# A mixture-of-experts layer: from all eight experts on every token to the two chosen ones, in gathered tiles

### What does this kernel compute?

```python
x = _layernorm(x + _L0_attn_ref(x, ...))     # 16 heads of 8, relative positions
x = _layernorm(x + _L0_ffn_ref(x, ...))
x = _layernorm(x + _L1_attn_ref(x, ...))     # 8 query heads of 128, one key/value head
x = _layernorm(x + _L1_ffn_ref(x, ...))

def _moe_forward(x, Wg, W1, W2, W3):         # W1, W3: 8 x 352 x 128, W2: 8 x 128 x 352
    xt = x.reshape(-1, D)                    # 4096 x 128 here
    scores = softmax(xt @ Wg.T)
    w, idx = jax.lax.top_k(scores, TOPK)
    w = w / (w.sum(axis=-1, keepdims=True) + 1e-20)
    cw = jnp.zeros((T, E)).at[jnp.arange(T)[:, None], idx].add(w)
    h = silu(einsum('td,ehd->teh', xt, W1)) * einsum('td,ehd->teh', xt, W3)
    out = einsum('teh,edh->ted', h, W2)
    return einsum('te,ted->td', cw, out).reshape(B, S, D)
```

### Which lines change?

- The router finds, for each token and each of its two experts, a row number: experts have regions in a DRAM buffer, and a row is the expert's region plus the count of earlier tokens that chose it (a product with a triangular and an all-ones bfloat16 table, then eleven small VectorE operations). GpSimd scatters the token's x3 row there, eight indirect DMAs of 128 rows per batch.
- Batches 0 to 6 are one group (63 tiles of 128 rows), batch 7 another (15 tiles). The number of tiles is that of the worst case, the expert of each tile and its rows are computed on the chip ("meta"), and read into registers on TensorE's and SyncE's queues.
- A tile is loaded (12 buffers, SyncE), transposed, multiplied with the expert's W1 and W3 (352 columns, tokens as stationary operand), run through silu and product, transposed in three blocks, multiplied with W2 and stored to the same rows. The 63 tiles use the psa banks, one set for all; the 15 alternate between psa and psb.
- Then GpSimd gathers both rows of each token back (64 indirect DMAs of 128 rows for eight batches), VectorE weights and adds them, layer norm, and the output is stored.
- Order: the 63 tiles stand behind the attention of batch 7 in TensorE's queue (b4 a1 b121 a191, where b are the 127 layer-1 steps of batch 7); gathers of all batches and the 15 tiles follow.
- Attention of layer 1 for batch 7 uses two score banks and one bank for transposes, as for the other batches, not four and two. Several buffers share storage, some steps are cut finer, and the order strings of the turns are new.

The diff, cut to its core (router ranks, meta and the zero fill of the buffers, about 60 lines, left out):

```diff
+LN_PARTS = 3
 U1 = H1 * TT
+GROUPS = [list(range(NB - 1)), [NB - 1]]
+CAP = [N * len(g) for g in GROUPS]
+TILES = [2 * c // P + E - 1 for c in CAP]
+FIRST_TILE = [sum(TILES[:g]) for g in range(len(GROUPS))]
+NTILE = sum(TILES)
+END_TILE = [f + n for f, n in zip(FIRST_TILE, TILES)]
+ROWS = [(E - 1) * c + P * k for c, k in zip(CAP, TILES)]
+GROUP_OF = [g for g, bs in enumerate(GROUPS) for _ in bs]
+BASES = len(GROUPS) * E
+SLOTS = 11
+META = 14
+XT_BUFS, YT_BUFS, LEAD = 12, 4, 10
+HP1 = P * len(KT)
+FOUND = 8
+WE = 2 * HF + P * len(KT)
...
+TENSOR_LAST = """
+    b4 a1 b121 a191"""
+TENSOR_TAIL = """
+    b48"""
...
+POOL_LAST = """
+    a1 b127 a186"""
+POOL_TAIL = """
+    a4 b7 a8 b9 a8 b9 a8 b9 a8 b14 a26"""
...
+        def tiles(g):
+            first, end = FIRST_TILE[g], END_TILE[g]
+            steps = [("mmeta", 0), ("mxin", first), ("mxin", first + 1)]
+            for n in range(first, end + 2):
+                for kind, m in (("mhid", n), ("mturn", n - 1), ("mdown", n - 2)):
+                    if first <= m < end:
+                        steps.append((kind, m))
+            return [(g, step) for step in steps]
...
+        def combine(g):
+            steps = []
+            for b in GROUPS[g]:
+                steps += [("mgather", (b, t)) for t in range(TT)] + [("mln1", (b, i)) for i in LN] + [("mout", b)]
+            return [(g, step) for step in steps]
...
+            interleave(tiles(0), [(NB - 1, s) for s in steps_b], step_m, step_b, last)
+            interleave(combine(0) + combine(1), tiles(1), step_m, step_m, tail)
...
+        def expert_banks(n):
+            return psb if n >= FIRST_TILE[-1] and n % 2 else psa
+        def bank_turn(n):
+            return n - (2 if n >= FIRST_TILE[-1] + 2 else 1)
...
+            def load(g, n):
+                if n >= XT_BUFS:
+                    sp.wait_ge(mT_mm, n - XT_BUFS + 1)
+                at = sp.value_load(where[0:1, 1, n:n + 1], min_val=0, max_val=ROWS[g] - P)
+                sp.dma_start(xt[:, n % XT_BUFS, :], sent[g][bass.ds(at, P)]).then_inc(xt_in[n % XT_BUFS], 16)
+                return at
+            def store(g, n, at):
+                sp.wait_ge(yt_ready, n + 1)
+                sp.dma_start(sent[g][bass.ds(at, P)], yt[:, n % YT_BUFS, :]).then_inc(made_out[n % YT_BUFS], 16)
+            for g, bs in enumerate(GROUPS):
+                sp.wait_ge(sent_in[g], 16 * 2 * TT * len(bs))
+                sp.wait_ge(where_ready, g + 1)
+                at = {}
+                for n in range(FIRST_TILE[g], END_TILE[g] + LEAD):
+                    if n < END_TILE[g]:
+                        at[n] = load(g, n)
+                    if n - LEAD in at:
+                        store(g, n - LEAD, at.pop(n - LEAD))
...
+                if kind == "slot" and i == 2:
+                    g = GROUP_OF[b]
+                    pool.wait_ge(zeroed, 16 * sum(-(-r * C // (P * 2 * N)) for r in ROWS))
+                    pool.wait_ge(rows_ready, 2 * (b + 1))
+                    for k in range(2):
+                        for t in range(TT):
+                            pool.indirect_dma_start(sent[g], bass.IndirectOffsetOnAxis(ap=rows[:, b, k, t:t + 1], axis=0),
+                                                    x3[:, b, t, :], None).then_inc(sent_in[g], 16)
...
+                if kind == "mhid":
+                    pool.wait_ge(hs_ready, i + 1)
+                    pool.wait_ge(up_ev, i + 1)
+                    if i >= 2:
+                        pool.wait_ge(gT_mm, i - 1)
+                    pool.tensor_tensor(gg[:, i % 2, 0:HF], hs[:, i % 2, :], up[:, i % 2, 0:HF], ALU.mult).then_inc(g_ready, 1)
...
+                if kind == "mgather":
+                    b, t = i
+                    if b == GROUPS[g][0] and t == 0:
+                        for k in range(YT_BUFS):
+                            pool.wait_ge(made_out[k], 16 * ((END_TILE[g] + YT_BUFS - 1 - k) // YT_BUFS))
+                    u = TT * b + t
+                    if u >= FOUND:
+                        pool.wait_ge(summed, 2 * (u - FOUND + 1))
+                    for k in range(2):
+                        pool.indirect_dma_start(found[:, u % FOUND, k, :], None, sent[g],
+                                                bass.IndirectOffsetOnAxis(ap=rows[:, b, k, t:t + 1], axis=0)).then_inc(found_in[u % FOUND], 16)
...
+            def expert_of(n):
+                at[n] = pe.value_load(where[0:1, 0, n:n + 1], min_val=0, max_val=WE * (E - 1))
+            def turn_rows(n, bank):
+                pe.wait_ge(xt_in[n % XT_BUFS], 16 * (n // XT_BUFS + 1))
+                return pe.transpose(bank[:, HF:HF + P], xt[:, n % XT_BUFS, :], ident[:]).then_inc(mT_mm, 1)
+            def step_m(g, kind, i):
+                if kind == "mmeta":
+                    pe.wait_ge(where_ready, g + 1)
+                    expert_of(FIRST_TILE[g])
+                if kind == "mxin":
+                    turn_rows(i, psa[:, i - FIRST_TILE[g]])
+                if kind == "mhid":
+                    if i < FIRST_TILE[g] + 2:
+                        pe.wait_ge(mT_ev, 2 * g + 2)
+                    else:
+                        pe.wait_ge(up_ev, i - 1)
+                    for w, free in enumerate((hs_ready, up_ev)):
+                        if bank_turn(i) >= 0:
+                            pe.wait_ge(free, bank_turn(i) + 1)
+                        ins = pe.matmul(expert_banks(i)[:, w, 0:HF], up[:, i % 2, HF:HF + P], we_sb[:, bass.ds(at[i] + HF * w, HF)],
+                                        start=True, stop=True).then_inc(up_mm, 1)
+                    if i + 2 < END_TILE[g]:
+                        turn_rows(i + 2, expert_banks(i)[:, 1])
+                    if i + 1 < END_TILE[g]:
+                        expert_of(i + 1)
+                if kind == "mturn":
+                    pe.wait_ge(g_ready, i + 1)
+                    if i == FIRST_TILE[g]:
+                        pe.wait_ge(gg_zero, 2 * g + 2)
+                    if bank_turn(i) >= 0:
+                        pe.wait_ge(gT_ev, bank_turn(i) + 1)
+                    for k in range(len(KT)):
+                        ins = pe.transpose(expert_banks(i)[:, TB, P * k:P * (k + 1)], gg[:, i % 2, P * k:P * (k + 1)], ident[:])
+                    ins.then_inc(gT_mm, 1)
+                if kind == "mdown":
+                    e = at.pop(i)
+                    pe.wait_ge(gT_ev, i + 1)
+                    if bank_turn(i) >= 0:
+                        pe.wait_ge(yt_ready, bank_turn(i) + 1)
+                    for k, (k0, kn) in enumerate(KT):
+                        ins = pe.matmul(expert_banks(i)[:, XB, 0:P], gT[0:kn, i % 2, P * k:P * (k + 1)],
+                                        we_sb[0:kn, bass.ds(e + 2 * HF + P * k, C)],
+                                        start=(k == 0), stop=(k == len(KT) - 1))
+                    ins.then_inc(y_mm, 1)
...
+            def step_m(g, kind, i):
+                if kind == "mxin":
+                    act.wait_ge(mT_mm, i + 1)
+                    act.activation(up[:, i % 2, HF:HF + P], psa[:, i - FIRST_TILE[g], HF:HF + P], ACT.Copy).then_inc(mT_ev, 1)
+                if kind == "mhid":
+                    act.wait_ge(up_mm, 2 * i + 1)
                     if i >= 2:
-                        act.wait_ge(hT_ready, units(b, NH, i - 1))
-                    act.activation(ups[0:kn, i % 2, :], psb[0:kn, (2 * i + 1) % 3, :], ACT.Copy, scale=0.5).then_inc(up_ev, 1)
-
-            run_turns(act, step_a, step_b, SCALAR_ORDER)
+                        act.wait_ge(hs_ready, i - 1)
+                    act.activation(th[:, i % 2, :], expert_banks(i)[:, 0, 0:HF], ACT.Tanh, scale=0.5).then_inc(tanh_done, 1)
+                    act.wait_ge(up_mm, 2 * i + 2)
+                    if i >= 2:
+                        act.wait_ge(g_ready, i - 1)
+                    if i + 2 < END_TILE[g]:
+                        act.wait_ge(mT_mm, i + 3)
+                        act.activation(up[:, i % 2, :], expert_banks(i)[:, 1, 0:HF + P], ACT.Copy).then_inc(up_ev, 1)
+                    else:
+                        act.activation(up[:, i % 2, 0:HF], expert_banks(i)[:, 1, 0:HF], ACT.Copy).then_inc(up_ev, 1)
+                if kind == "mturn":
+                    act.wait_ge(gT_mm, i + 1)
+                    if i >= 2:
+                        act.wait_ge(y_mm, i - 1)
+                    act.activation(gT[:, i % 2, :], expert_banks(i)[:, TB, 0:HP1], ACT.Copy).then_inc(gT_ev, 1)
+                if kind == "mout":
+                    act.wait_ge(y_ready, TT * (i + 1))
+                    act.dma_start(out[i:i + 1].rearrange("b (t p) c -> p (b t) c", p=P), y).then_inc(y_free, 16)
...
+                if kind == "mhid":
+                    dve.wait_ge(tanh_done, i + 1)
                     if i >= 2:
-                        dve.wait_ge(hT_ready, units(b, NH, i - 1))
-                    dve.scalar_tensor_tensor(hs[0:kn, i % 2, :], th[0:kn, i % 3, :], 1.0, psb[0:kn, (2 * i) % 3, :],
```

(100 more changed lines are left out.)

360 lines of the change are left out of this document (203 added, 157 removed).

### What did one profiled run look like?

How to read it: one execution, slowest core, us unless ns; L and a number is a source line. 1 busy time by engine, 2 the same in 40 slices (tenths; PEclk the granted TensorE clock), 3 DMA queues, 4 the chain that set the end, 5 groups by cost and what they waited for, 6 DMA issues and landing times. The chain is left out here.

```text
span 1906.1 us, 35901 instructions
## 1 busy us (share of the span) xinstructions
PE 1735.0 (91%) x12400; PEld 1172.2 (61%) x12400; DVE 1319.2 (69%) x3402; ACT 1026.4 (54%) x2875; POOL 721.9 (38%) x807
## 2 busy tenths in 40 slices
PE   4967999989998899989999899998999989998988
PEld 3544775657665575656756577565765657565755
DVE  4966776687766777668775787758876677766433
ACT  1643855458453584527744386544855358453833
POOL 2632335432354333443344333444325433342033
PEclk7987999999899999999999999899989999999989
DMA  6102000020001100020000200002000110000000
GB/s 151 48 1 56 1 2 1 9 54 2 1 1 37 26 2 1 1 57 6 1 1 1 61 1 2 1 1 62 1 2 1 27 30 2 1 1 7 1 1 6
DMA packets 29204, 31.89 MB, mean 17 GB/s; under 512 B 2528, under 2 KB 26080, under 8 KB 28768
## 3 DMA queue, kind: packets, MB, share of 16 engines
q1 hardware_dynamic: 29024, 29.60, 6.4%
HBM read 21.20 MB, written 8.39 MB: 16 GB/s over the span
## 5 line engine op out<-in xcount | busy, mean ns | idle before, releaser
L418 POOL TENSOR_TENSOR pwin<-prob,second_sb 128x288 f32<-128x288 f32 (+1 forms) x256 | 199.8, 780 | 657.2 <-ACT prob L762 657.2
L762 ACT ACTIVATE prob<-psa,negmax 128x128 f32<-128x128 f32 (+1 forms) x480 | 249.4, 524 | 200.9 <-DVE negmax L934 198.9
L468 POOL TENSOR_TENSOR q<-p1T,ups 128x512 f32<-128x512 f32 (+1 forms) x192 | 251.7, 1314 | 262.3 <-ACT ups L879 180.8
L511 PE MATMUL psa<-first_sb,prob 128*128 128x128 f32 x1200 | 227.0, 288 | 5.1 <-ACT prob L762 1.7
L1158 DVE SCALAR_TENSOR_TENSOR p1T<-p,psb 128x512 f32<-128x512 f32 (+1 forms) x192 | 130.9, 682 | 131.7 <-ACT p L873 116.5
L523 PE MATMUL psa<-probT,vp 128*32 128x128 f32 x2560 | 196.8, 285 | 21.6 <-DVE probT L996 16.5
L743 PEld LDWEIGHTS psb<-w_sb,q 128*128 128x128 f32 (+1 forms) x1536 | 184.2, 191 | 50.4 <-issue 36.0
L930 DVE TENSOR_TENSOR psa<-psa,corr 128x256 f32<-128x256 f32 (+1 forms) x240 | 109.5, 456 | 149.8 <-PE psa L495 143.0
L728 PE MATMUL psb<-yT,w_sb 128*128 128x512 f32 (+1 forms) x384 | 208.2, 625 | 0.0
L511 PEld LDWEIGHTS psa<-first_sb,prob 128*128 128x128 f32 x1200 | 142.2, 144 | 102.2 <-issue 62.4
L732 PE MATMUL psb<-yT,w_sb 128*128 128x512 f32 (+1 forms) x384 | 201.4, 606 | 3.2 <-DVE p1T L1158 2.9
(11 more groups left out here) (181 smaller groups left out, 2903.3 us busy)
## 6 DMA issues: line engine op xcount, KB each, us to landing
qk_parts<-parts SPq DMA_DIRECT2D x16, 384.0 KB, 2.6
qs<-qk_parts SPq DMA_DIRECT2D x96, 64.0 KB
ks<-qk_parts SPq DMA_DIRECT2D x96, 64.0 KB
w_sb<-in_w SPq DMA_DIRECT2D x2, 1408.0 KB, 15.9
x_sb<-in_x SPq DMA_DIRECT2D x8, 256.0 KB, 3.2
out<-y SPq DMA_DIRECT2D x8, 256.0 KB, 2.5
w_sb<-in_w SPq DMA_DIRECT2D x2, 512.0 KB, 19.5
wq_sb<-in_wq SPq DMA_DIRECT2D x1, 512.0 KB, 7.1
```

Source lines behind the costliest of these rows:

```text
L418: pool.tensor_tensor(pwin[:, p % 2, :, w0:WG, :], prob[:, p % 2, :, n - (WG - w0) * R:n].rearrange("p h (w r) -> p h w r", r=R), near[:, w ...
L468: pool.tensor_tensor(hT[0:kn, e % 2, k, :], hs[0:kn, i % 2, :], ups[0:kn, i % 2, :], ALU.mult).then_inc(hT_ready, 1)
L511: ins = pe.transpose(turned_at(b, par)[:, P * j:P * j + P], prob[:, p % 2, par, P * j:P * j + P], ident[:])
L762: act.activation(prob[:, p % 2, par, 0:n], scores_at(b, p)[:, par, 0:n], ACT.Exp, bias=negmax[:, p, par:par + 1], accum_out=rowsum[:, t, h ...
```

### How long did it take before?

| | before |
|---|---|
| profiled execution, its own time | 1907.96 us |
| its span | 1906.1 us |
| TensorE busy | 1735.0 us (91%) |
| VectorE busy | 1319.2 us (69%) |
| ScalarE busy | 1026.4 us (54%) |
| GpSimd busy | 721.9 us (38%) |
| mean granted TensorE clock | 0.958 of full speed |
| HBM read and written | 21.20 and 8.39 MB |

### What happened to the run time?

Run time went up by 5.3%.

The changed kernel took 2014.1 us (median of four runs, 2007.28 to 2019.34) against 1913.9 us before: 5.3% slower, ratio 1.0529, 95% interval 1.0467 to 1.0591. The profiled execution took 2007.28 us, its span is 2005.5 us.

A forecast was written before the change was run, and what follows sets the result against it. TensorE was taken to bound the stretch that the change thins, busy 232 of 250 us. The terms 1911 - 400 - 71 + 183 + 6 + 92 gave 1721 us; 1715 us was predicted, range 1630 to 1810.

The forecast's parts named there:

- the forecast took off 471: Expert time removed from the old kernel: 400 us over seven turns and 71 us of batch 7's own experts.
- Of 63 us I count 57: Seven turns: of 63 us of expert products per batch, 57 come off, giving a 169 us turn and 400 us saved.
- Forecast 2.9 us each and 183 us: 63 tiles after batch 7's attention: 2.6 us each on TensorE, 2.9 with reading the expert number, adding 183 us.
- Small scatters hide in turns: GpSimd's scatters of token rows: claimed to be hidden within the turns, with no time added to the sum.
- The rival that I named, at 1990 us: Non-overlapping tiles at 5.4 us, gathers 2.5 us each, turns 175 us: about 1990 us; slower by over 1% given 0.04.
- Forecast 92 us: Tail after the 63 tiles: 80 us of gathers beside 15 tiles, 12 for first transfers and last norm.
- a pick between 24 and 160 us: 64 closing gathers on GpSimd: bounds 0.37 and 2.5 us each, 24 to 160 us in all; 80 taken.
- Forecast 6 us more for two banks fewer: Batch 7's layer-1 attention: losing two banks adds 6 us.

### Why was the prediction wrong?

**The main cause.** The change takes 63 us of TensorE's work out of each of seven turns, 440 us in all, and the turns get only 144 us shorter (226.1 to 205.5 us each); what it puts at the end, where no layer runs beside it, is 162 us of tiles and 144 us of gathers, sums and norms, in place of 78 us. A turn could not shrink with TensorE's load, although TensorE was busy 94% of it, because not far below it stands the chain of layer 0 from engine to engine. Run by itself in the old order, with all of layer 1 left out, layer 0 takes 200 us per batch, and 190 with the clock kept up. With the experts alone left out of the old kernel a turn still takes 214 us; with their products kept on TensorE and nothing else of them, 224 us. In a turn 63 us of products were worth 10 us, and in the whole kernel all the experts' work on all engines was worth 163 us (1920.8 to 1757.4 us), where the forecast took off 471.

**"Of 63 us I count 57."** This is the step that failed. I had read that TensorE is the tightest engine (232 of 250 us) and that the experts fill its waits, and then took off nearly all of the filler's time, for a turn of 169 us. Both readings were right, and the second forbids the sum: work that fills waits gives its time back only where there was no wait. Measured, of 63 us came back 20.6. Taking the experts out of the old order gives only 12 of them, 2 us in layer 0's attention and the others between two batches. The remaining 8 come from the rest of the change (new order, finer steps), which was not tried by itself. The turns were 256 us longer than the sum had them, out of a miss of 299 us.

**The clock.** Between two batches TensorE, busy 27 of 48 us, has a granted clock of 0.57, between its levels of 1.2 and 2.4 GHz; with experts beside that stretch it was 1.00. The Trainium skill ("TensorE: Matmul & The Clock Gate", What's actually happening) says that the array falls to 1.2 GHz when it idles and comes back under load; the trace agrees. It is the smaller part: with 25 us of needless products there, the clock was 1.00, the stretch 44 us, the mean turn 204.6 us and the kernel 2002 us. Some of those products stood in the chain's way, so the clock's own price lies between these 4 us and the 11 by which TensorE's work there is longer (27 us, and 16 without the needless ones at full clock).

**The tiles.** Forecast 2.9 us each and 183 us; measured 2.29 us and 162 us, with TensorE in front, as forecast. The forecast had 2.6 us of products and transposes and added 0.3 for reading the expert's number into a register, which cost TensorE nothing that shows; the four transposes took 0.11 us each and not 0.18. On the other side 18 us lie at the two ends of the tiles. "Small scatters hide in turns" was wrong for the last batch: its eight scatters stand in GpSimd's queue before the first tile product, and TensorE waits 8 us for it. The rival that I named, at 1990 us, had tiles that do not overlap (5.4 us each) and gathers of 2.5 us. Neither happened, and it too had turns of 175 us; that the measured time lies near it is chance.

**The closing stretch.** Forecast 92 us, measured 144. The gathers took what I gave them, 80 us, or 64 times 1.25 us; that was luck, a pick between 24 and 160 us without a row that priced them. Left out was that they share GpSimd's queue with 15 tile products, eight norms and the waits of both. GpSimd stood still 20 us before tile products and 12 us before norms. With the gathers moved ahead of the norms this stretch was 7 us shorter, and the whole kernel, at 2011 us, not measurably faster. The record of a gather is its issue alone: the Trainium skill ("Perfetto Trace Analysis", DMA Instruction — SWDGE (GPSIMD)) says that the profile's end of such a DMA is the end of descriptor generation, not of the transfer. The trace agrees: of the last gather of one batch the record ends at 1963.65 us, and VectorE, which waits for its rows, starts at 1965.26 us.

**Batch 7's attention.** Forecast 6 us more for two banks fewer, measured 15 us more up to the first tile. Of these 9 are in the attention up to its output projection; the rest is router and ranks, behind which the tiles stand in TensorE's queue.

### What carries over to other kernels?

Before time is taken off for work that leaves a busy engine, ask what that engine would do in its place: if another chain runs through all engines beside it, the stretch cannot become shorter than that chain alone. Two runs of copies with work left out put bounds on such a change, and no table of busy shares does. Leaving out the other layers measures the floor (200 us here, under a turn of 226). Leaving out all the work that is to be made cheaper measures the most that can be won in that order (163 us here, where 400 were hoped for in the turns alone).

The floor belongs to the order and the buffers, not to the mathematics. In the copy with layer 0 alone the first batch, with four score banks and two pairs under way, took 133 us, and every later one, with two banks and one pair, some 200. A wider ring beside layer 1, which uses the other four banks, was not tried; but the chain is where a next change has to start.

Work that fills waits is nearly free where it is, and costs its full time when it is gathered at the end, so less work in a worse place can be slower. By the forecast's own prices the products of the 78 tiles are 146 us against 500 for the old ones, and with their transposes 202. The first 63 tiles alone took 162 us, as much as all experts on all batches had been worth where they stood.

### What did the runs show of the hardware?

An indirect DMA of 128 rows of 512 bytes takes GpSimd 1.25 us from start to start (0.95 us in the record), and mostly 1.40 us behind the first of a row of eight. Scatters have 1.26 us; for gathers it is the same with tiles beside them and without. A matmul whose operand address comes from a register runs at the price of a fixed one: two products of 352 columns start 1.19 us before what follows them, and 352/512 of a fixed product's 0.86 us, twice, is 1.18. The register steps between are 0.04 to 0.05 us each, and the 0.3 us in which the expert's number is read pass under running products. TensorE's clock was at half in most of a kernel that had it busy 62% of the time (0.61 with layer 0 alone) and near full with needless products in the waits (0.94), at a gain of 5% per batch.
